# Attention values of a head group as one run of two key blocks, in place of two runs of one

**Trace summary.** The page is one execution under the profiler, slowest core; times in us unless marked ns, Lnnn a source line. Parts: engine busy times, 40 slices in busy tenths (PEclk is TensorE's granted clock), DMA queues, the critical chain, the costliest instruction groups (busy, mean ns, idle before and its releaser), DMA issues. The chain is left out here.

```text
span 1339.7 us, 29277 instructions
## 1 busy us (share of the span) xinstructions
PE 1188.6 (89%) x9266; PEld 675.7 (50%) x9267; DVE 865.2 (65%) x1493; ACT 717.2 (54%) x1585; POOL 291.2 (22%) x270
## 2 busy tenths in 40 slices
PE   4888857999999999999999999999999329999997
PEld 2555533344444444444444444444443218999997
DVE  6333313877867867867867867867861636666665
ACT  1555522366666666666656656666656414444442
POOL 4424312001202202202202202302302421111111
PEclk9999987799999999999999999999999659999999
DMA  3575795465644644644644654654401636666663
GB/s 126 216 278 222 258 189 214 72 99 91 105 85 85 106 81 79 104 87 83 103 84 79 104 87 75 102 92 76 93 2 34 250 121 230 231 229 232 228 233 117
DMA packets 85379, 180.33 MB, mean 135 GB/s; under 512 B 11534, under 2 KB 52177, under 8 KB 79058
## 3 DMA queue, kind: packets, MB, share of 16 engines
q1 hardware_dynamic: 81874, 171.24, 51.8%
q0 software_dynamic: 3456, 8.46, 1.8%
HBM read 91.36 MB, written 46.35 MB: 103 GB/s over the span
## 5 line engine op out<-in xcount | busy, mean ns | idle before, releaser
L661 DVE TENSOR_REDUCE nm<-psA 128x1 f32<-128x640 f32 (+3 forms) x512 | 510.8, 1017 | 156.4 <-PE psA L965 153.5
L921 ACT ACTIVATE wide<-psS 128x512 f32<-128x512 f32 (+1 forms) x896 | 451.3, 574 | 246.0 <-PE psS L985 126.3
L982 PE MATMUL psS<-W 104*128 104x512 bf16 (+3 forms) x1024 | 298.2, 346 | 24.9 <-ACT wide L921 23.8
L994 PE MATMUL psO<-wide,W 128*32 128x512 f32 (+3 forms) x2048 | 229.5, 532 | 0.0
L982 PEld LDWEIGHTS psS<-W 104*128 104x128 bf16 x1024 | 92.2, 98 | 241.6 <-ACT wide L921 182.0
L963 PE MATMUL psA<-W 96*128 96x512 bf16 x512 | 201.7, 394 | 12.3 <-PEq L177 7.5
L964 PE MATMUL psA<-W 96*128 96x128 bf16 (+3 forms) x512 | 157.2, 307 | 0.0
L1322 ACT ACTIVATE g<-fH,b1T 128x128 f32<-128x128 f32 x320 | 91.2, 368 | 117.9 <-PE fH L1411 114.5
L1411 PE MATMUL fH<-hh,wide 128*128 128x128 bf16 x1920 | 121.8, 221 | 5.1 <-DVE hh L1348 5.1
L1411 PEld LDWEIGHTS fH<-hh,wide 128*128 128x128 bf16 x1920 | 115.0, 99 | 7.3 <-issue 5.6
L965 PE MATMUL psA<-mask_q,identb 128*128 128x128 bf16 x512 | 115.2, 225 | 0.0
(11 more groups left out here) (167 smaller groups left out, 1370.6 us busy)
## 6 DMA issues: line engine op xcount, KB each, us to landing
wide<-W SPq DMA_DIRECT2D x40, 1024.0 KB
W<-qk_parts SPq DMA_DIRECT2D x192, 128.0 KB, 5.1
qk_parts<-part SPq DMA_DIRECT2D x16, 1152.0 KB, 4.4
v_quads<-vs SPq DMA_DIRECT2D x8, 2048.0 KB, 7.4
W<-v_quads SPq DMA_DIRECT2D x32, 512.0 KB, 7.0
W<-qk_parts SPq DMA_DIRECT2D x192, 64.0 KB, 4.6
stage<-in_L_ffn_w_dram SPq DMA_DIRECT2D x16, 512.0 KB, 7.6
wide<-in_L_ffn_w_dram SPq DMA_DIRECT2D x4, 2048.0 KB, 8.3
```

The costliest lines, as they stand in the source:

```text
L661: dve.tensor_reduce(nm[q % 2][:, i, h:h + 1], ps[:, 0:TM + (i + 1) * P], AX.X, ALU.max, negate=True).then_inc(row_read, 1)
L921: act.activation(pr[g % 2][:, h, 512 * k:512 * k + width(bank)], psS[cols_r.bank(kind, "exp", q, u, k)][:, 0:width(bank)], ACT.Exp).then_i ...
L982: ins = pe.matmul(ps[:, at:at + nq], ks[q][0:SROWS + MROWS, h, kb * P:(kb + 1) * P], qs[q][0:SROWS + MROWS, h, q0:T], start=True, stop=not ...
L994: ins = pe.matmul(psO[32 * h:32 * h + 32, q0:T], vq[q][:, kb, h, :], pr[g % 2][:, h, at:at + T - q0], start=kb == 0, stop=kb == KB - 1)
```

**Starting point.**

- time, median of 3 runs: 1341.2 us (1340.57 to 1341.44)
- the profiled execution: its time, its span: 1341.46 us, 1339.7 us
- busy over the span: PE, DVE, ACT: 1188.6 us (89%), 865.2 us (65%), 717.2 us (54%)
- granted TensorE clock, mean: 0.953 of full speed
- a sequence in mid attention, 482 to 585 us: PE, DVE, ACT busy: 98.89, 77.87, 64.34 us of 103
- line 994 (values): matmul records, busy: 2048, 229.5 us
- PE waiting for exponentials ahead of line 982, 300 to 1080 us: 23.5 us in 34 waits

**Task.**

```python
def _L0_xattn_ref(x, mem, Wq, Wkv, Wout, bout):      # x: (8,512,256), mem: (8,512,256)
    q = x @ Wq
    xc = jnp.concatenate((mem, x), axis=1)
    k, v = jnp.split(xc @ Wkv, 2, axis=-1)
    ...                                               # to_heads: 16 heads of 16
    dots = jnp.einsum('bhid,bhjd->bhij', q, k) * scale
    dots = jnp.where(mask[None, None], -jnp.inf, dots)   # key j > query i + 512
    attn = jax.nn.softmax(dots, axis=-1)
    out = jnp.einsum('bhij,bhjd->bhid', attn, v)
    ...
    return out @ Wout + bout

x = x + jnp.tanh(g_xattn[0]) * _L0_xattn_ref(_layernorm(x), ctx_1024, ...)
x = x + jnp.tanh(g_ffn[0]) * _L0_ffn_ref(_layernorm(x), ...)   # 8 experts, best one of each token
```

**Change tried.** The function that multiplies exponentials by values loses its choice of blocks and always does both; for groups 0, 1 and 2 it is called once, behind step h = 1 of the next group. The number, shape and order of the value matmuls among themselves stay as they are.

```diff
-                def values(exped, q, g, parts=(0, 1)):
+                def values(exped, q, g):
 
                     pe.wait_ge(col_read, exped)
                     blocks = [(kb, q0, 512 * k + at) for k, bank in enumerate(banks(g)) for kb, q0, at in bank]
-                    for kb, q0, at in [blocks[part] for part in parts]:
+                    for kb, q0, at in blocks:
                         for h in range(HQ):
                             ins = pe.matmul(psO[32 * h:32 * h + 32, q0:T], vq[q][:, kb, h, :], pr[g % 2][:, h, at:at + T - q0],
                                             start=kb == 0, stop=kb == KB - 1)
-                    if parts[-1] == 1:
-                        ins.then_inc(pv_done, 1)
+                    ins.then_inc(pv_done, 1)
...
-                                if g > 0 and h in (1, 3):
-                                    values(cols_r.count(b, kind, "exp", q, 4 * g - 1, 1), q, g - 1, (h // 2,))
+                                if g > 0 and h == 1:
+                                    values(cols_r.count(b, kind, "exp", q, 4 * g - 1, 1), q, g - 1)
```

**Predicted.** The prediction took TensorE to bound the attention stage: 23 us saved on 96 removed runs against 16 us of new waits gave -7 us, so 1334 us, range 1322 to 1342.

**Effect.** Slower: a run takes 1.7% more time than it did.

The changed kernel takes 1364.62 us (median of 4 runs, 1363.27 to 1365.56) against 1341.32 us beside it: ratio 1.0173, 95% interval 1.0155 to 1.0191. That is 23.3 us slower. Its profiled execution spans 1361.5 us, 21.8 us more than before.

What follows compares the result with a forecast made beforehand.

Steps and rivals of the forecast that it cites:

- 23 us of savings: TensorE's stream, groups 0 to 2 of 32 quads: 96 value runs removed at 0.24 us each, 23 us saved.
- 16 us of waits: Attention stage, around the longer value runs: VectorE and ScalarE run dry, new waits of 0.5 us a quad, 16 us.
- That TensorE bounds the whole stage: Attention stage: TensorE busy 98.9 of 103 us a sequence, so its stream time and added waits decide.
- What each run removed saves: Value matmuls: changing from bf16 to fp32 and back costs 0.09 us in, about 0.15 out; 0.24 a run.
- 0.3 us of them on ScalarE's banks: Four steps without value work after a long run, groups 0 and 1: three banks run out, 0.3 us a quad.
- The prediction's way to the other side: Tail's ScalarE copies and VectorE sums fall into long gaps: waits 0.9 us a quad, 1347 us; slower given 0.09.
- That nothing else moves: Rest of the kernel: no other effect, as the values' inputs are ready at the earlier place; no size added.

**Why the prediction was wrong.**

The prediction was 1334 us, faster by 7; the time is 1364.6, slower by 23.3. It summed 23 us of savings and 16 us of waits. The step that failed is the term of the waits: the 23.3 us lost and the 16 us that the change does save leave some 39 us, 1.2 us a quad in place of 0.5. The savings were too high as well, with 23 us in place of 16.

**The main cause.** A value run that is twice as long (1.85 us of TensorE's stream in place of 1.00) leaves VectorE without row scores, and once VectorE is behind, TensorE waits for it to free one of the two buffers psA: at the row scores 98 times at the weight load in place of 7 (46.4 us in place of 3.3), at the projection 14 times in place of 7. With VectorE's maxima taken over half the columns, the loss of 23.3 us was gone: the same change took the median from 1327.0 to 1323.2 us. Each period of a quad outside quad 2 and the last one got shorter by 0.34 to 0.46 us, where with the full maxima it got 0.1 to 1.17 us longer. That the time VectorE takes for the maxima is what turns the gain into a loss is shown by this pair.

**That TensorE bounds the whole stage: this premise let the waits be taken too small.** It was read from averages over a sequence, TensorE 98.9 us busy of 103 and VectorE 77.9, which leave VectorE much to spare. By quads, VectorE is busy for 21.07 of 21.91 us in quad 0, where the reciprocals and shuffles of the sequence before fall. There the two engines ran almost level: with the maxima halved the quad took 21.56 us, so VectorE cost it 0.35 us before the change, and had 0.84 us to spare at most. The long runs add two idle times, 0.52 and 0.26 us, to the one of 0.81 us that VectorE has there in either kernel. It fell back by 0.59 us at the first long run and by 1.16 in all behind the third, and the quad lost 1.17 us. With seven sequences this one quad costs 8 us.

Quad 1 lost 1.1 us, another 8 us in all, with VectorE at 70%. There the busy share does not show it. The projection (line 1004, in the changed kernel 1003) takes psA buffers too, and the long run came when VectorE had one maximum at hand. VectorE then stood idle for 1.87 us in place of 1.01, and the projection waited for it 0.49 us more; with the join behind step 5 alone, quad 1 lost 0.46 us. By the Trainium skill, page "Perfetto Trace Analysis", section "Identifying the Most-Contended Engine", the most-contended engine is the one with the highest occupancy, and it is the one to improve first; for VectorE the page takes its busy share as that measure. The trace agrees in part: VectorE has 96% in quad 0, against 76% over the sequence, but quad 1 lost as much at 70%.

**What each run removed saves: the price was right, its reason was not, and it was counted too often.** The estimate was 0.24 us for each run removed, put down to the change between bf16 and fp32. The joined run shows the price: 1.85 us for what took 2.00, and one entry of 0.09 us less. But it goes with the tiles and not with the type: an fp32 matmul of 128 columns follows a bf16 one after 0.06 us, and a bf16 matmul in tiles of 8 columns after 0.15. Behind step 11 the run had been followed by the shift rows (line 971), which came 0.88 us behind it and not 1.00, and which now pay an entry of 0.15 us of their own: there the join saves 0.03 us. So a quad saves 0.51 us and not 0.72: 16 us and not 23. With the maxima halved the change shortened a quad by 0.34 to 0.46 us.

**The waits: the mechanism was named, the size was less than half.** The prediction put 0.5 us of new waits on a quad. The measured ones, as the loss plus the 0.51 us saved, are 1.7 us in quad 0, 1.6 in quad 1, 0.9 in quads 2 and 3, and 0.6 without a tail. It placed 0.3 us of them on ScalarE's banks, but TensorE's waits ahead of the key scores did not grow (23.5 to 22.9 us in all). Only the last quad, which has no maxima, points to ScalarE: it took 1.57 us more, with ScalarE idle for 7.1 us in place of 5.3. The prediction's way to the other side, the tail's copies on ScalarE and sums on VectorE falling into the long gaps, with 0.9 us of waits a quad and 1347 us, comes nearest. A sequence with a tail lost 3.05 us, and a quad without one only 0.1 to 0.2. But with a tail the waits come to 1.3 us a quad, and those that grew in the trace are for VectorE.

**That nothing else moves** missed the clock. In quad 2, TensorE waits for ScalarE in steps 4 and 5, and in some sequences its granted clock then halves for 3.4 us, which costs about 1.5 us. In the profiled executions it did so in four of the seven sequences with a tail before and in three after, so it does not explain the 23 us. But with the maxima halved it took away the gain (seven sequences against none), and it makes the single joins dearer. With one group's runs joined alone the kernel took 10.8, 17.4 and 13.1 us more, far from a third of 23.3 each.

What stays open is why those parts do not add up to the whole, beyond the clock: where the clock stayed up a sequence lost 1.1, 1.5 and 1.2 us by the single joins and 3.1 by all three. Open too is how much ScalarE would hold back if VectorE were quite free: putting the row scores first behind each long run moved part of the waits from VectorE to ScalarE (31.7 us at the key scores in place of 22.9) and left the time at 1365.9 us.

**What to carry to other kernels.**

Take the busy share by the shortest part of the loop that differs, not by its whole period: an engine with 76% on average may be at 96% in one part and have nothing to spare there. Then look at the order of work too, as quad 1 lost as much with VectorE at 70%. What a run on the producing engine may last is set by the work that a consumer has at hand when the run starts, and not by what its buffers could hold: two maxima are 2.0 us and the run 1.85, and yet VectorE stood idle for 1.87 us. Interleaving that looks like wasted changes of tile (here 0.24 us each) can be what keeps the consumers fed.

**What the runs showed of the hardware.**

The granted clock falls in short spells inside a loop that is otherwise at full speed. One quad 2 of the kernel before:

```profile
494.50:496.80 2.30, 1.15 (x6) 0.60 (x7) 0.82 (x1) 2.30 (x6) 0.00 (x0) 1.00 1.15 116
496.80:499.90 3.10, 3.10 (x13) 0.61 (x12) 0.96 (x1) 1.20 (x3) 0.00 (x0) 0.51 1.00 200
499.90:505.00 5.10, 5.10 (x38) 2.65 (x37) 3.41 (x5) 3.94 (x8) 0.00 (x0) 0.97 0.00 0
```

The engine was busy for 1.15 of the 2.3 us ahead, then ran at 0.51, that is near 1.2 GHz in place of 2.4, and was back at 0.97 in the next 5.1 us; the quad took 29.15 us, and 27.60 in sequences where the clock stayed. By the Trainium skill, page "TensorE: Matmul & The Clock Gate", Part 1, these are the clock's only two levels for one core, and activity releases the throttle; the trace agrees on both, with means of 0.51 and then 0.97 over these windows. Whether a given sequence is hit changed from kernel to kernel with otherwise equal waits: with the maxima halved TensorE waited 1.3 and 1.0 us there in both kernels, and the clock fell in none of seven sequences in the one and in all seven in the other. Each fall costs about 1.5 us, so seven come to some 10 us, an estimate.
